# Third pass of a graph network: a group's one-hots by eight comparisons with a number for each partition

## The edit

In the third pass the one comparison of `columns`, repeated for 8 chunks of edges, with the relative destinations, repeated for 128 columns, becomes eight comparisons, each of `columns` with one column of the destinations as a number for each partition. The output is the same tile in the same layout, and the semaphore is raised by the last of the eight. The first two passes are left as they were.

```diff
                         if layer == 2:
-                            made = make_hot(layer, this.slot, rel[:, g * C:(g + 1) * C])
+                            for c in range(C):
+                                made = V.tensor_scalar(hot[this.slot][:, c, :], columns[:, :], rel[:, g * C + c:g * C + c + 1],
+                                                       None, ALU.is_equal)
                         else:
```

## What the kernel has to compute

```python
def _gnn_layer(x, W, b, src, dst):                       # passes 1 and 2
    msg = x[src] @ W.T + b
    summed = jax.ops.segment_sum(msg, dst, num_segments=N_NODES)
    cnt = jax.ops.segment_sum(jnp.ones((src.shape[0],), msg.dtype), dst, num_segments=N_NODES)
    return summed / jnp.maximum(cnt, 1.0)[:, None]
...
m_in = jnp.concatenate([x[src], et], axis=-1)            # pass 3; et = edge_emb_W[edge_type]
m = jax.nn.relu(m_in @ msg_W.T + msg_b)
agg = jax.ops.segment_sum(m, dst, num_segments=x.shape[0])
deg = jax.ops.segment_sum(jnp.ones_like(dst, dtype=x.dtype), dst, num_segments=x.shape[0])
agg = agg / jnp.clip(deg, 1.0)[:, None]
out = agg @ upd_W.T + upd_b
h = x + out
```

## Baseline

| | before |
|---|---|
| time, median of 3 runs | 1713.16 us (1711.56 to 1714.04) |
| the profiled execution's own time | 1711.71 us |
| its span in the profile | 1709.9 us |
| TensorE busy | 1525.4 us (89%) |
| VectorE busy | 1203.0 us (70%) |
| GpSimd busy | 1160.7 us (68%) |
| ScalarE busy | 500.3 us (29%) |

### One profiled run, no edit

How to read it: one execution, slowest core, us unless ns; L and a number is a source line. 1 busy time by engine, 2 the same in 40 slices (tenths; PEclk the granted TensorE clock), 3 DMA queues, 4 the chain that set the end, 5 groups by cost and what they waited for, 6 DMA issues and landing times.

```text
span 1709.9 us, 37650 instructions
## 1 busy us (share of the span) xinstructions
PE 1525.4 (89%) x14583; PEld 1265.4 (74%) x14583; DVE 1203.0 (70%) x2935; ACT 500.3 (29%) x738; POOL 1160.7 (68%) x1156
## 2 busy tenths in 40 slices
PE   0189998999999997799999999599999999999996
PEld 0178887888888787345555557488989999999995
DVE  6889888889988875012333323477788988898986
ACT  1534443344344445000111111322222322232322
POOL 3477777767776544667777776277777777777772
PEclk9999999999999999899999999699999999999998
DMA  4444444445444444788878888545555655566652
GB/s 118 137 151 152 153 164 149 139 162 169 153 155 159 159 152 145 235 258 248 256 238 259 275 279 249 176 150 183 184 185 178 188 171 182 189 191 184 185 168 73
DMA packets 179054, 312.11 MB, mean 183 GB/s; under 512 B 28611, under 2 KB 123413, under 8 KB 178869
## 3 DMA queue, kind: packets, MB, share of 16 engines
q1 hardware_dynamic: 137910, 225.66, 39.6%
q0 software_dynamic: 40960, 83.95, 18.0%
HBM read 228.39 MB, written 81.11 MB: 181 GB/s over the span
## 4 chain that ended last, share of the span: by engine, by line
PE 45%; POOL 20%; DVE 17%; issue 11%; DMA 3%; DVEq 2%; ACT 2%; SPq 0%; POOLq 0%; ACTq 0%
PE banks L1242 45%; POOL rows L920 20%; DVE region_b L1723 3%; DVE region_a L1723 2%; DMA region_a<-near_tab 1%; DVE region_b L1755 1%; DVE src_hot L1723 1%; DVEq L2211 1%; DVE hot L1723 1%; DVE src_in_all L1723 1%; DMA rows<-table,src_all 1%; ACT region_a L996 1%; DVE x_or_cnt L2225 1%; DVE stats L1615 1%; DVE region_b L1748 1%
## 5 line engine op out<-in xcount | busy, mean ns | idle before, releaser
L920 POOL DMA_INDIRECT rows<-table,src_all x992 | 1090.2, 1099 | 425.9 <-issue 312.4
L1242 PE MATMUL banks<-region_a,htab 128*128 128x256 bf16 (+1 forms) x4128 | 637.7, 305 | 14.1 <-issue 10.2
L1242 PEld LDWEIGHTS banks<-region_a,htab 128*128 128x128 bf16 (+1 forms) x4128 | 404.1, 98 | 181.6 <-issue 19.2
L1194 ACT ACTIVATE region_a<-banks 128x1024 bf16<-128x1024 f32 (+2 forms) x272 | 234.7, 863 | 341.0 <-PE banks L1242 340.8
L1242 PE MATMUL banks<-region_a 128*128 128x256 f32 (+1 forms) x1896 | 331.1, 322 | 0.0
L1242 PEld LDWEIGHTS banks<-region_a 128*128 128x128 f32 (+1 forms) x1896 | 264.3, 161 | 33.1 <-issue 3.6
L2219 DVE TENSOR_TENSOR agg<-agg,banks 128x128 f32 (+1 forms) x171 | 54.8, 320 | 325.0 <-PE banks L1242 259.2
L1242 PE MATMUL banks<-hot,rows 128*128 128x128 bf16 (+1 forms) x2560 | 211.6, 239 | 13.7 <-DMA rows<-table,src_all 10.5
L1242 PEld LDWEIGHTS banks<-hot,rows 128*128 128x128 bf16 (+1 forms) x2560 | 202.9, 129 | 24.8 <-issue 17.9
L2275 DVE TENSOR_SCALAR region_a<-columns,slot_dst 128x256 f32<-128x256 f32 x676 | 212.6, 382 | 0.0
L1242 PE MATMUL banks<-type_rows,region_b 128*128 128x128 bf16 x1092 | 178.9, 220 | 1.0 <-DVE region_b L2135 1.0
(11 more groups left out here) (220 smaller groups left out, 1479.2 us busy)
## 6 DMA issues: line engine op xcount, KB each, us to landing
region_a<-near_tab SPq DMA_DIRECT2D x100, 384.0 KB, 4.4
near_tab<-region_a SPq DMA_DIRECT2D x68, 448.0 KB
region_b<-in_etype SPq DMA_DIRECT2D x52, 512.0 KB, 5.3
near_tab<-region_a SPq DMA_DIRECT2D x68, 384.0 KB
region_a<-near_tab SPq DMA_DIRECT2D x32, 512.0 KB, 5.1
rows<-table,src_all POOLq DMA_INDIRECT x992
src_in_all<-src_tab SPq DMA_DIRECT2D x52, 224.0 KB
region_b<-type_tab SPq DMA_DIRECT2D x52, 224.0 KB
```

Source lines behind the costliest of these rows:

```text
L920: nc.gpsimd.indirect_dma_start(out=to[:, c, :], out_offset=None, in_=tab[layer], in_offset=bass.IndirectOffsetOnAxis(ap=cols[:, c:c + 1], ...
L1194: nc.scalar.activation(near[slot][:, at:at + own, :], near_ps[h][:, 0:own, :], ACT.Copy)\
L1242: return nc.tensor.matmul(to, left, right, start=start, stop=stop)
```

## Timing with the edit

Change in run time: +0.65%.

The changed kernel takes 1725.19 us (median of 10 runs, 1722.05 to 1734.68), the kernel before, run beside it, 1715.4 us (10 runs): a ratio of 1.0065, 95% interval 1.0046 to 1.0084. It is slower by about 10 us. The profiled execution of the changed kernel is a long one, 1736.34 us with a span of 1734.6 us, so its trace shows the loss at about twice its usual size.

The account below looks back on a forecast made before the run. TensorE was taken to bound the third pass, busy 99.97 of 100 us. The eight add 0.6 us a group, 31 us of VectorE's time, little of it reaching the end: 1714.0 us, range 1709.5 to 1724.0.

Parts of the forecast that it names:

- The cost of the eight: VectorE, third pass: eight 128x128 comparisons at 0.24 us each, 1.9 us, adding 0.6 us a group, 31 us in all.
- the one nanosecond that the estimate leaned on: VectorE: the 1024-column form from int32, 753 ns, is under one nanosecond a column, so much of 0.31 us is fixed cost.
- That a delay fits into the 3 us: Destination one-hots end at 1402.94 us, sums needing them start at 1405.91 us; a 0.6 us delay fits between.
- The 3.7 us given as TensorE's longest wait for VectorE: Third pass: TensorE's longest row of waits for VectorE was 3.7 us.
- That VectorE's idle time, 1.2 us a group, takes up the rest: Between 1500 and 1600 us VectorE idles 11 us, about 1.2 us a group; little of the added time reaches the end.
- That a later one-hot would first shorten the addition's wait for TensorE: VectorE's addition of type rows to gathered rows waited 49.9 us for TensorE; a later one-hot shortens this first.
- That the change touches VectorE alone: Third pass: the change touches only VectorE, 52 times, once for each gathered group.
- The rival, slower if the eight cost 2.4 us or more: 1.1 us more a group uses up VectorE's idle time; 0.2 to 0.3 us comes through, about 1727 us; slower: chance 0.30.

## Afterwards

### Why the prediction was wrong

The forecast was 1714.0 us, between 1709.5 and 1724.0, with no change the likeliest; measured were 1725.19 us, 0.65% over the kernel before. The main cause is in two parts that both begin at the eight comparisons. They keep VectorE 1.65 us in place of 1.21 us, which makes the destination one-hots behind them late, and TensorE stops for these ahead of its picks. And in their form, with a number for each partition, 22 of GpSimd's gathers are held for up to 3.4 us in place of 0.94 us, against 2 of at most 2.1 us before, in a pass where the gathers were near their limit. The first part alone, with eight comparisons of two tensors (1.69 us, gathers as long in sum as before), cost 7 us (ratio 1.0049), and that went when TensorE's wait was moved behind the picks (1.0007). The form alone, measured with that wait moved, cost 6 us (1.0046 with a number for each partition, 1.0007 with two tensors). Together they cost 10 us; intervals some 3 us wide to either side leave open how far the two overlap. With half the gathers left out the loss was 2 us, within the noise. That the form costs its 6 us by way of the held gathers is read from the traces and from that run; no run held gathers by other means.

- **The cost of the eight, estimated at 1.9 us, 0.6 us more a group: right in total, by luck.** Undisturbed they take 1.65 us, 0.44 us more. The mean of 1.9 us comes from time in which single ones were held, which the estimate did not have: one lasted 1.96 us, where the median is 0.28 us. (The comparison that goes took 1.3 ns a column, not the one nanosecond that the estimate leaned on.)
- **That a delay fits into the 3 us between the destination one-hots' end and the sums that need them: the step that failed.** The sums start 3 us later, but TensorE asks for the one-hots before the picks that go ahead of the sums. In the unit that was shown, from 1401 us of the kernel before, the one-hots ended at 1402.94 us and the picks began at 1404.57 us: 1.6 us, not 3, and other units had none (5 stops, 2.6 us in all, in the trace of the kernel before). The 3.7 us given as TensorE's longest wait for VectorE is another wait, for source one-hots; those 5 stops stand in the profile under "issue". The room of a wait is measured to the first instruction behind it in the waiting engine's program, not to the one that reads the data.
- **That VectorE's idle time, 1.2 us a group, takes up the rest: wrong as the rows were read.** Part of that idle time was waiting for gathers at the addition of the type rows (25.1 us before). It cannot be filled ahead of time: VectorE stands there in order, and comes late to the next source, group and destination one-hots. With half the gathers it waited for them only 3.8 us, and the same eight comparisons went through.
- **That a later one-hot would first shorten the addition's wait for TensorE: right, and not enough.** That wait fell from 49.9 us to 19.4 us, while the wait for gathers rose from 25.1 us to 57.9 us.
- **That the change touches VectorE alone: wrong.** GpSimd's instructions did not change, but its gathers went from 424.5 us to 452.9 us. Eight gathers at 0.94 us with 0.30 us between them make 10 us of a group's 11 us, so GpSimd had hardly more room than TensorE, and the forecast did not price it.
- **The rival, slower if the eight cost 2.4 us or more: the right side by the wrong way.** Its 1.1 us more a group is less than the 1.2 us idle, so the loss did not follow even by its own sum. VectorE's idle time was not used up (12.5 us of 100 us between 1500 and 1600 us in the changed kernel); at 1.69 us, with the gathers no longer in sum than before, 7 us of loss were there.

The traces show how a comparison holds a gather, in either form. In the kernel before, 30 of the 44 gathers that begin during the one comparison of two tensors end 0.80 to 0.85 us after it, and so behind the types' one-hots (0.74 us), and the next gather begins 0.30 us later. With a number for each partition most gathers pass the eight comparisons (42 of 58 in at most 1.1 us, against 15 of 44 with the one comparison). 14 of the 22 long ones follow a gather that ended 0.09 us ahead of the types' one-hots, so they begin 0.22 us into these and are held to the end of the destination one-hots and beyond. In the kernel before no gather begins between 0.1 and 0.3 us into the types' one-hots. What the gathers last beyond 0.94 us each sums to 36 us for those that begin in the types' one-hots, in place of 5.5 us, and to 19 us for those that begin in the group's own comparisons, in place of 18 us. So a comparison of two tensors does not leave gathers alone; where it lets them go is what kept them out of the longer row of instructions behind it. This is read from the traces: no run moved the types' one-hots alone.

The Trainium skill, "SBUF — State Buffer", section "Who interferes with whom", states that VectorE's second pair of ports to the on-chip memory is shared with GpSimd, that an instruction that takes its one tensor through both ports locks GpSimd out, descriptor writing included, and that a comparison of two tensors stands in the way of GpSimd's reads only. The trace agrees on the first form: all 22 long gathers lie over comparisons with a number. On the second it goes further: gathers are held by comparisons of two tensors too, 30 of 44 in the kernel before. Whether it is a gather's reading of its row numbers that waits there, no run shows.

The Trainium skill, "VectorE: DVE Perf Modes", section "Mode 2×_2P — use both read ports for one tensor", says that an instruction which reads its one tensor through both ports gives two results a cycle, and that one of two tensors cannot do this. At 128 columns little of that is seen: 1.65 us for eight in the one form, 1.69 us in the other.

One thing stays open in part. Of the 21 us by which the third pass is longer in the profiled execution (587.7 us in place of 566.3, from the first group's relu to the last's), TensorE's stops behind late destination one-hots and at the groups' sums explain some 12 (16.3 us in place of 3.9). The granted clock fell to the lower of its two levels (1.2 GHz) once in that time, for 3.4 us at 1297 us, behind stops of TensorE of 0.9 and 1.2 us (0.98 between 1200 and 1300 us, 1.00 before); that can be no more than 2 us of the rest. An estimate from the matmuls' starts, set against the median spacing of the same neighbours in the kernel before, gives stops of 25 us in place of 6 (those over 0.1 us), so most of the rest is probably the part of the stops that the modelled ends of matmuls cover.

### What to carry to other kernels

Where an in-order engine waits, the slack of what it waits for ends at the first instruction behind the wait: look for that row, and move a wait behind work that does not need it before trusting the slack. Splitting a VectorE instruction into eight is paid in fixed cost: here each of the eight takes 0.21 us in either form, where an eighth of the one instruction is 0.15 us. And where GpSimd issues gathers at close to the pace of the loop, the form of VectorE's instructions, not only their time, belongs to the sum: either form can hold a gather back, and where it lets the gather go decides what the next one meets.

### What the runs showed of the hardware

- One gather can be held over several VectorE instructions in a row, not only the one it met: 3.17 us in place of 0.94 us, over the types' one-hots (0.74 us) and seven destination one-hots (1.92 us), with its end 0.81 us after theirs. Others were let in between; which, the traces do not tell.
- A comparison of two tensors holds a gather as well: the gathers that begin during the one comparison of the kernel before last up to 2.02 us, and 30 of 44 end 0.80 to 0.85 us after it.
- It goes the other way too, and there GpSimd's addition of two tensors weighs more than its gathers: one 128x128 comparison lasted 1961 ns where the median is 277 ns, and ended 0.1 us after such an addition of 1.29 us. Eight that take 1.65 us took up to 3.35 us with it, and three of the one comparisons of the kernel before 2.96 us in place of 1.21 us. Beside a gather alone, three single ones of the changed kernel took 0.48 us.
